# Memory attention weighs in three rounded products, keys split by ScalarE and GpSimd, probabilities in a ring of two

## The diff under test

Weighing becomes three products of rounded (fp32r) parts: high by high, low by high, high by low. The context lands in `nat_raw`; ScalarE rounds a chunk (128x2048) into `nat_hi`, and GpSimd subtracts in pieces of 128x1024 into `nat_lo`, which lies where `nat_raw` lies. Probabilities are no longer kept whole: ScalarE rounds each transposed chunk into a ring of two, and VectorE subtracts to give its low part. These splits are placed between VectorE's other steps, the order of TensorE's steps between the tiles changes, and the sixth block's weights wait for the last chunk's weighing.

```diff
-        ctx_nat, = place(0, ("ctx_nat", [P, KVT, D], F32))
-        pT, = place(64 * KB, ("pT", [P, KVT, T], F32))
+        nat_hi, nat_lo = place(0, ("nat_hi", [P, KVT, D], F32R), ("nat_lo", [P, KVT, D], F32R))
+        nat_raw, = place(64 * KB, ("nat_raw", [P, KVT, D], F32))
+        p_ring, = place(WORK + 4 * (TT * NKV + NKV + TT * CH + DT * D), ("p_ring", [P, 2, 2, CT, P], F32R))
...
                 e.wait_ge(m_scored, NCH + j + 1)
-                e.dma_start(ctx_nat[:, CT * j:CT * (j + 1), :], a["ctx"][:, CT * j:CT * (j + 1), :]).then_inc(ctx_in[j // 2], 16)
+                if j >= 4:
+                    e.wait_ge(nat_rounded, j - 3)
+                e.dma_start(nat_raw[:, CT * j:CT * (j + 1), :], a["ctx"][:, CT * j:CT * (j + 1), :]).then_inc(NAT_IN[j][0], 16)
...  turn(i, n)
                 if s >= 2:
-                    e.wait_ge(p_moved, s - 1)
+                    e.wait_ge(p_split, s - 1)
...  weigh_chunk(i, n)
-                for kt in range(CT * n, CT * (n + 1)):
-                    t = e.matmul(banks[4 + i][:], pT[:, kt, i * P:(i + 1) * P], ctx_nat[:, kt, :], start=(kt == 0), stop=(kt == KVT - 1))
-                if n == NCH - 1:
-                    t.then_inc(m_weighed, 1)
+                for c in range(CT):
+                    kt = CT * n + c
+                    if i == 0 and c % 2 == 0:
+                        e.wait_ge(nat_split, kt // 2 + 1)
+                    three = three_pass([((p_ring[:, s % 2, 0, c, :], p_ring[:, s % 2, 1, c, :]), (nat_hi[:, kt, :], nat_lo[:, kt, :]))])
+                    for m, (l, r) in enumerate(three):
+                        t = e.matmul(banks[4 + i][:], l, r, start=(kt == 0 and m == 0), stop=(kt == KVT - 1 and m == 2))
+                t.then_inc(m_weighed, 1)
...  TensorE, order
+            for n in range(NCH):
+                turn(0, n)
+                if n:
+                    weigh_chunk(0, n - 1)
+            weigh_chunk(0, NCH - 1)
+            turn_av(0)
+            turn(1, 0)
+            turn(1, 1)
+            project_out(0)
+            weigh_chunk(1, 0)
+            for n in range(2, NCH):
+                turn(1, n)
+                weigh_chunk(1, n - 1)
+            norm_turn(e, 4, 0, att_mem[1][5], av_bank(0))
+            weigh_chunk(1, NCH - 1)
...  ScalarE
+            def round_natural(j):
+                e.wait_ge(*NAT_IN[j])
+                e.copy(nat_hi[:, CT * j:CT * (j + 1), :], nat_raw[:, CT * j:CT * (j + 1), :]).then_inc(nat_rounded, 1)
...
                 store(1, j)
                 if 1 <= j <= QUARTERS:
                     exponentials4(0, j - 1)
+                if j >= 2:
+                    round_natural(j - 2)
+            round_natural(NCH - 2)
             for n in range(NCH):
                 move_back(0, n)
+                if n == 1:
+                    round_natural(NCH - 1)
...  VectorE
+            def split_p(i, n):
+                s = i * NCH + n
+                e.wait_ge(p_moved, s + 1)
+                e.tensor_tensor(p_ring[:, s % 2, 1], banks[s % 2][:].rearrange("p (c t) -> p c t", c=CT), p_ring[:, s % 2, 0].bitcast(F32),
+                                ALU.subtract).then_inc(p_split, 1)
...  keep_best(i), before the MAX8 group of chunk j
+                    if i == 1 and j == 2:
+                        split_p(0, 0)
+                    if i == 1 and j in (2, 4, 6):
+                        split_p(0, j // 2)
...  best_of_tile(i), before it and after round r
+                if i == 1:
+                    split_p(0, 4)
...
+                    if i == 1 and r in (1, 3, 5):
+                        split_p(0, 5 + r // 2)
...  mask_tile(i), after quarter n
+                    if i == 1 and n == 1:
+                        split_p(1, 0)
+                        split_p(1, 1)
...
+            keep_best(1)
+            best_of_tile(1)
+            scale_av(0)
+            mask_tile(1)
+            add_memory(0)
+            for n in range(2, NCH):
+                split_p(1, n)
+            scale_av(1)
+            add_memory(1)
...  GpSimd
+            def split_natural(u):
+                two = slice(2 * u, 2 * u + 2)
+                e.wait_ge(nat_rounded, u // 2 + 1)
+                e.tensor_tensor(nat_lo[:, two, :], nat_raw[:, two, :], nat_hi[:, two, :].bitcast(F32), ALU.subtract).then_inc(nat_split, 1)
+
+            for u in range(KVT // 2):
+                if u == 3:
+                    over_anywhere(0)
+                if u == 4:
+                    e.wait_ge(p_kept, QUARTERS)
+                split_natural(u)
+            over_anywhere(1)
...  weights of the sixth block
-            e.wait_ge(m_weighed, TT)
+            e.wait_ge(m_weighed, TT * NCH)
```

More of the change, by code:

```diff
@@ L1639, in build @@
         whole, = place(WORK + 4 * (TT * NKV + NKV + TT * CH + DT * D + 2 * DT * T + 64), ("whole", [P, NKV], F32))
-        ctx_nat, = place(0, ("ctx_nat", [P, KVT, D], F32))
-        pT, = place(64 * KB, ("pT", [P, KVT, T], F32))
-        NAT_IN = [max(value for b, value in [*landing.values(), (3, 0)] if b == n) + 32 for n in range(4)]
+        nat_hi, nat_lo = place(0, ("nat_hi", [P, KVT, D], F32R), ("nat_lo", [P, KVT, D], F32R))
+        nat_raw, = place(64 * KB, ("nat_raw", [P, KVT, D], F32))
+        p_ring, = place(WORK + 4 * (TT * NKV + NKV + TT * CH + DT * D), ("p_ring", [P, 2, 2, CT, P], F32R))
+        NAT_IN = [(ctx_in[j % 4], max(value for b, value in [*landing.values(), (3, 0)] if b == j % 4) + 16 * (1 + j // 4)) for j in range(NCH)]
+        nat_rounded, nat_split, p_split = sems("nat_rounded nat_split p_split")
         coef_raised, coef_ready, q4_projected, q4_rounded, q4_split = sems(
@@ L1717, in weigh_chunk @@
             def weigh_chunk(i, n):
-                e.wait_ge(p_moved, i * NCH + n + 1)
-                if i == 0 and n % 2 == 0:
-                    e.wait_ge(ctx_in[n // 2], NAT_IN[n // 2])
+                s = i * NCH + n
+                e.wait_ge(p_split, s + 1)
                 if i == 0 and n == 0:
                     e.wait_ge(m_stored, TT * NCH)
-                for kt in range(CT * n, CT * (n + 1)):
-                    t = e.matmul(banks[4 + i][:], pT[:, kt, i * P:(i + 1) * P], ctx_nat[:, kt, :], start=(kt == 0), stop=(kt == KVT - 1))
-                if n == NCH - 1:
-                    t.then_inc(m_weighed, 1)
+                for c in range(CT):
[6 more added lines that the diff above has]
+                t.then_inc(m_weighed, 1)
             def turn_av(i):
@@ L1754, in tensor_memory @@
             score_tile(1)
[L1755 to L1765, removed]
+            for n in range(NCH):
[13 more added lines that the diff above has]
+            weigh_chunk(1, NCH - 1)
             e.wait_ge(ln_xT, TT * 4 + 1)
-            e.wait_ge(p_moved, TT * NCH)
+            e.wait_ge(p_split, TT * NCH)
             project_qk(e, 1, range(4), 0, P)
@@ L1793, in move_back @@
                     e.wait_ge(m_scored, TT * NCH)
-                e.copy(pT[:, CT * n:CT * (n + 1), i * P:(i + 1) * P],
-                       banks[s % 2][:].rearrange("p (c t) -> p c t", c=CT)).then_inc(p_moved, 1)
+                if s >= 2:
+                    e.wait_ge(m_weighed, s - 1)
+                e.copy(p_ring[:, s % 2, 0], banks[s % 2][:].rearrange("p (c t) -> p c t", c=CT)).then_inc(p_moved, 1)
+            def round_natural(j):
+                e.wait_ge(*NAT_IN[j])
+                e.copy(nat_hi[:, CT * j:CT * (j + 1), :], nat_raw[:, CT * j:CT * (j + 1), :]).then_inc(nat_rounded, 1)
             def av_tile(i):
@@ L1819, in scalar_memory @@
                     exponentials4(0, j - 1)
+                if j >= 2:
+                    round_natural(j - 2)
+            round_natural(NCH - 2)
             for n in range(NCH):
                 move_back(0, n)
+                if n == 1:
+                    round_natural(NCH - 1)
                 if n >= NCH - QUARTERS:
                     exponentials4(1, n - NCH + QUARTERS)
+            av_tile(0)
             for n in range(NCH):
                 move_back(1, n)
-                if n == 2:
-                    av_tile(0)
             norm_move(e, 4, 0, av_bank(0))
@@ L1894, in mask_tile, with scale_av, add_memory @@
                 e.reciprocal(best(i, 15), best(i, 14)).then_inc(p_inverted, 1)
-            def av_tile(i):
-                e.wait_ge(m_weighed, i + 1)
+            def scale_av(i):
+                e.wait_ge(m_weighed, NCH * (i + 1))
                 e.wait_ge(p_inverted, i + 1)
                 e.tensor_scalar(av[:, i, :], banks[4 + i][:], best(i, 15), None, ALU.mult).then_inc(av_ready, 1)
+            def add_memory(i):
                 e.wait_ge(m_out, i + 1)
@@ L1906, in vector_memory @@
             split_q4(0)
[L1907 to L1912, removed]
+            keep_best(0)
+            best_of_tile(0)
+            mask_tile(0)
+            keep_best(1)
[7 more added lines that the diff above has]
+            add_memory(1)
         def find_coefficient(e):
@@ L1932, in gpsimd_memory, with over_anywhere @@
```

(4 more changed lines are left out.)

## The computation

```python
qkv = x @ W_qkv.T
Q = qkv[..., :D]
coef = (alpha * beta_q + (1.0 - alpha) * beta_k) * scale * tau
scores = coef * jnp.einsum('bsd,bnd->bsn', Q, K_mem)
scores = scores - jnp.max(scores, axis=-1, keepdims=True)
thr = jax.lax.top_k(scores, clip_k)[0][..., -1:]
scores = jnp.where(scores < thr, -jnp.inf, scores)
att = jax.nn.softmax(scores, axis=-1)
out = jnp.einsum('bsn,bnd->bsd', att, V_mem)
return out @ W_o.T
...
x = x + _L1_xattn_ref(_layernorm(x, axis=-1), ..., ctx_2048, ctx_2048, 54)
```

## Baseline

| | |
|---|---|
| measured, median of 3 | 1645.56 us (1644.67 to 1647.32) |
| span of the profiled execution | 1644.6 us |
| TensorE busy | 1614.1 us, 98% |
| VectorE busy | 1087.0 us, 66% |
| ScalarE busy | 689.6 us, 42% |
| GpSimd busy | 130.8 us, 8% |
| weighing matmuls (L1724), share of the chain that ended last | 3% |

### Profiler output for the unedited kernel

One profiled execution on the slowest core, in us unless ns is written; L12 is line 12 of the kernel. 1 busy time (PEld: TensorE's weight loads), 2 busy tenths in 40 slices (PEclk: granted clock), 3 DMA queues, 4 the chain that ended last, 5 costly groups with the idle time before them and its releaser, 6 DMA issues.

```text
span 1644.6 us, 22490 instructions
## 1 busy us (share of the span) xinstructions
PE 1614.1 (98%) x8722; PEld 1251.9 (76%) x8722; DVE 1087.0 (66%) x1733; ACT 689.6 (42%) x933; POOL 130.8 (8%) x218
## 2 busy tenths in 40 slices
PE   9999999999999999999999999999989999999998
PEld 8887888888888888888888888887757746554444
DVE  4445787777778777777777769999483741743333
ACT  4334454454445454444444446556231321322221
POOL 0001000000100000010000001111000000011110
PEclk9999999999999999999999999999999999999999
DMA  7876655554665555555545453335220516479994
GB/s 236 225 228 187 160 132 158 151 145 120 179 156 140 148 144 151 134 168 141 131 133 127 132 132 110 102 103 173 84 99 31 205 52 279 205 227 427 422 423 184
DMA packets 125513, 282.93 MB, mean 172 GB/s; under 512 B 7712, under 2 KB 83680, under 8 KB 119264
## 3 DMA queue, kind: packets, MB, share of 16 engines
q1 hardware_dynamic: 103104, 200.75, 38.7%
q0 software_dynamic: 22304, 80.75, 16.4%
HBM read 206.99 MB, written 74.48 MB: 171 GB/s over the span
## 4 chain that ended last, share of the span: by engine, by line
PE 83%; DVE 8%; DMA 3%; ACT 3%; issue 3%; SPq 0%; POOL 0%; DVEq 0%; ACTq 0%
PE bank L41 19%; PE bank L478 19%; PE bank L448 17%; PE bank L500 6%; PE bank L2105 5%; PE bank L1724 3%; PE bank L499 3%; PE bank L2144 2%; PE bank L2130 2%; DMA wk_raw<-in_wv 1%; PE bank L526 1%; PE bank L2134 1%; DVE e_parts L851 1%; DVE S L830 1%; PE bank L2090 1%
## 5 line engine op out<-in xcount | busy, mean ns | idle before, releaser
L478 PE MATMUL bank<-wv_parts,cT_hi 128*128 128x512 f32 x1024 | 333.8, 390 | 1.7 <-DMA wv_parts<-wv_dram 1.6
L478 PEld LDWEIGHTS bank<-wv_parts,cT_hi 128*128 128x128 f32 x1024 | 192.2, 188 | 42.4 <-DMA wv_parts<-wv_dram 2.0
L851 DVE TENSOR_TENSOR e_parts<-S,e_parts 128x1024 fp32r<-128x1024 f32 (+1 forms) x129 | 156.8, 1215 | 84.1 <-ACT e_parts L656 81.9
L448 PE MATMUL bank<-cT_hi,wk_hi 128*128 128x512 f32 x512 | 204.6, 400 | 1.2 <-DVE cT_lo L783 1.2
L448 PE MATMUL bank<-cT_lo,wk_hi 128*128 128x512 f32 x512 | 199.8, 390 | 0.0
L448 PE MATMUL bank<-cT_hi,wk_lo 128*128 128x512 f32 x512 | 199.7, 390 | 0.0
L647 ACT ACTIVATE S<-S 128x1024 f32<-128x1024 f32 (+1 forms) x129 | 135.9, 1053 | 152.0 <-DVE S L830 151.5
L478 PE MATMUL bank<-wv_parts,cT_lo 128*128 128x512 f32 x512 | 199.3, 389 | 0.0
L843 DVE TENSOR_TENSOR esum<-esum,S 128x512 f32<-128x512 f32 x210 | 145.0, 691 | 71.7 <-ACT S L647 68.1
L656 ACT CAST e_parts<-S 128x1024 fp32r<-128x1024 f32 (+1 forms) x129 | 134.8, 1045 | 134.5 <-PE bank L500 129.4
L803 DVE TENSOR_TENSOR mx<-mx,S 128x512 f32<-128x512 f32 x222 | 152.9, 689 | 13.1 <-ACT S L641 9.3
(11 more groups left out here) (289 smaller groups left out, 2591.9 us busy)
## 6 DMA issues: line engine op xcount, KB each, us to landing
w<-in_w_moe SPq DMA_DIRECT2D x32, 2304.0 KB, 15.9
v_dram<-v_out SPq DMA_DIRECT2D x112, 512.0 KB, 5.1
v_back<-v_dram POOLq DMA_DIRECT2D x110, 512.0 KB
ctx_nat<-in_ctx SPq DMA_DIRECT2D x8, 1024.0 KB, 4.6
ctx_raw<-in_ctxT SPq DMA_DIRECT2D x7, 1024.0 KB, 8.7
v_dram<-v_back SPq DMA_DIRECT2D x14, 512.0 KB, 4.5
v_late<-v_dram POOLq DMA_DIRECT2D x14, 512.0 KB
wv_parts<-wv_dram POOLq DMA_DIRECT2D x6, 1024.0 KB, 8.2
```

The lines of the kernel that those rows point to most:

```text
L448: t = e.matmul(banks[b][:], l, r, start=(c == 0 and m == 0), stop=(c == DT - 1 and m == 2))
L478: t = e.matmul(banks[b][:], l, r, start=(c == 0 and m == 0), stop=(c == DT - 1 and m == 2))
L851: e.tensor_tensor(lo, S[:, of_chunk(j, m), :], hi.bitcast(F32), ALU.subtract).then_inc(e_split, 1)
```

## On the chip

Slower: a run takes 1.1% more time than it did.

The kernel after takes 1664.36 us (median of 4, 1663.31 to 1664.88) beside 1646.44 us for the kernel before on the same chip: ratio 1.0109, interval 1.0097 to 1.0121, slower by about 18 us. The profiled execution spans 1662.6 us. TensorE's busy time falls from 1614.1 to 1610.7 us, GpSimd's rises from 130.8 to 168.8 us. From the end of the last weighing to the end of the span it is 269.2 us before (1375.45 to 1644.6) and 269.2 us after (1393.35 to 1662.6), so the loss lies ahead of that point.

The account below looks back on a forecast made before the run. TensorE was taken to set the time; -11.5 + 7 + 3 + about 2 us came to about zero. GpSimd and clock risks lifted the likeliest time a little above that, to 1649 us, range 1641 to 1659.

Parts of the forecast that it names:

- lower clock: On TensorE: an idle TensorE may be granted less clock; no size given, only lifting the likeliest time above the sum.
- ScalarE's order: On ScalarE: seven of eight key rounding copies, estimated 2 us each, precede the first probability chunk; TensorE weighs about 7 us later.
- GpSimd as a risk: On GpSimd: 128x1024 subtractions, unpriced by any row, end near 1341 us; tile 0's reduction stands behind three; no size summed.
- The rate: On GpSimd: a 128x1024 subtraction takes 2.3 us, supposing twice VectorE's rate.
- The saving on TensorE: In TensorE's weighing: twelve rounded matmuls replace eight, 2.72 against 3.44 us; 0.7 us saved a chunk, 11.5 us over sixteen.
- VectorE's own delay: On VectorE: it loses the same time and gets eight splits of 0.7 us; tile 1's mask moves from 1331.21 to near 1344 us.
- sum of about zero: Over the changed stretch: -11.5 + 7 + 3 + about 2 us of waits for splits between chunks.
- the waits between the tiles: On TensorE: done with tile 0 near 1342 us, it waits about 3 us for the scaling and the first quarter.

## Review

### Why the prediction was wrong

The prediction was 1649 us (1641 to 1659), near no change; measured were 1664.4 us, 18 us over the kernel before.

**The main cause of the measured outcome.** GpSimd's two partition reductions, 0.4 us each, stand in one queue with the new 2.35 us subtractions, and GpSimd changes its code between the two kinds of work. With the reductions alone replaced by a copy of a column, and all sixteen subtractions kept, the kernel took 1647.5 us, 2.9 us over the kernel before on the same chip: 15.0 of the 17.9 us are gone. With the subtractions alone cut short it took 1651.4 us (6.7 us over), with both 1646.1 us (1.4 us over). Each reduction gives VectorE its leave to mask; the first came at 1313.78 us instead of 1299.82, the second at 1357.63 instead of 1329.30. TensorE began to weigh at 1324.79 us instead of 1309.79 and stood idle from 1353.5 to 1360.4 us between the tiles. The loss adds up on TensorE: 15.0 us of later start, 6.9 us idle between the tiles, about 4 us of lower clock (1.7 in the first chunk, 2.3 between the tiles) and about 3 us of small waits, less the 10.9 us that the products save, make the 17.9 us by which the weighing ends later.

| | last score matmul starts | reduction (or copy), tile 0 | weighing starts | reduction (or copy), tile 1 | weighing ends |
|---|---|---|---|---|---|
| before | 1308.14 | 1299.82 | 1309.79 | 1329.30 | 1375.45 |
| after | 1308.48 | 1313.78 | 1324.79 | 1357.63 | 1393.35 |
| reductions left out | 1307.82 | 1305.32 | 1316.49 | 1342.82 | 1376.74 |
| subtractions short | 1306.25 | 1308.18 | 1319.17 | 1344.65 | 1378.50 |
| both | 1306.69 | 1300.70 | 1314.08 | 1340.45 | 1374.39 |
| both, ScalarE's order | 1306.14 | 1300.16 | 1310.98 | 1336.14 | 1370.04 |
| tile 0's reduction first | 1307.52 | 1299.20 | 1314.91 | 1351.56 | 1386.40 |

The profiled executions come to this stage up to 2.3 us apart, as the first column shows, so times of two rows are compared less that difference.

Two choices of order carry the late reductions on to TensorE, and no run tests them. The split of the first probabilities stands in VectorE's queue behind 2.9 us of MAX8 (1321.27 to 1324.06 us), while TensorE waits 5.42 us for it. And tile 0's scaling, which TensorE needs next, now stands behind tile 1's flag; before, it ran at 1340.64 us and TensorE did not wait for it.

**The step that failed: GpSimd as a risk and not a term.** The prediction wrote that tile 0's reduction "now stands behind three of them" and gave it no time. It put the end of the subtractions near 1341 us, "just as the last chunk of tile 0 wants them", and added nothing for GpSimd to its sum; they ended at 1351.8 us. It asked when TensorE wants the low parts, not when VectorE wants the reduction that stands behind them all. The rate was right (2.3 us estimated; thirteen took 30.60 us, 2.35 each). What it left out were the three changes of code, from one kind of work to the other: the work after them began 7.6, 7.0 and 5.6 us later (1306.2 to 1313.78, 1314.16 to 1321.16, 1352.00 to 1357.63). In the second of these VectorE's masks, which end at 1320.9 us, also lie, and every run that goes back to subtractions has them there. They are not all of the wait: with tile 0's reduction put ahead of all subtractions the masks ended at 1306.4 us and the first subtraction still began only at 1308.10, 8.5 us after the reduction. The sizes go with the DMA traffic: the changes to the reduction took 7.6 and 7.7 us while 350 to 392 GB/s were moved, and 5.6 and 5.7 us at 94 GB/s and less. That the traffic is what slows them is not shown. The trace before could not price the changes, as both of its own lay in idle stretches.

**The saving on TensorE was nearly right.** A chunk was to save 0.7 us, sixteen 11.5 us. Measured: 3.88 us a chunk before, 3.20 us after, 0.68 x 16 = 10.9 us.

**ScalarE's order was a real cost, and in the changed kernel it was hidden.** Seven rounding copies of the keys ahead of the first probabilities were to delay the first weighing by 7 us. In the changed kernel ScalarE was free at 1314.6 us (1315.5 to 1317 predicted) but then waited 3.95 us, since tile 0's mask came later still. With no reductions and short subtractions it shows: weighing began 5.7 us later than before, counted from the last score matmul, and moving three of the seven rounding copies behind the first probability move took the time from 1646.1 to 1642.8 us, 3.3 us.

**VectorE's own delay was about as foreseen.** Tile 1's mask was foreseen near 1344 us, from 1331.21, and came at 1360.23 us. With the reductions left out its flag came at 1343.04 us and the mask at 1345.73 us; the other 14 us or so are GpSimd's. So the prediction's sum of about zero describes the kernel without GpSimd's burden, 1.4 to 2.9 us over the kernel before. In part that is luck, as errors cancel: the start came 5.7 instead of 7 us late and the waits between the tiles came to 1.5 us (0.91 and 0.55, reductions left out) instead of 3, while the lower clock, which had no term, cost the first twelve products 2.7 us.

**The lower clock was named and not priced.** Windows of the changed kernel: start and end, length, then busy time and number of instructions for TensorE's matmuls, its weight loads, VectorE, ScalarE and GpSimd, then TensorE's granted clock, DMA share and GB/s.

```profile
1318.00:1324.00 6.00, 1.37 (x7) 0.97 (x5) 5.93 (x24) 2.97 (x3) 2.84 (x2) 0.50 0.00 0
1324.00:1330.00 6.00, 5.21 (x18) 4.20 (x19) 4.17 (x19) 0.07 (x1) 6.00 (x3) 0.64 0.00 0
1330.00:1336.00 6.00, 6.00 (x31) 4.91 (x30) 5.45 (x25) 1.10 (x2) 6.00 (x4) 1.00 0.00 0
...
1360.00:1368.00 8.00, 7.54 (x21) 4.46 (x21) 6.84 (x13) 1.76 (x3) 0.00 (x0) 0.63 0.00 1
```

After the first idle stretch (8.53 us) TensorE was granted 0.50, its 1.2 GHz level, from 1318 to 1324 us. After the second (6.89 us) the mean of 0.63 is 0.50 up to 1364 us and 1.00 from 1366 us: eight transposes took 1.97 us (0.88 at 2.4 GHz) and the output projection of tile 0 took 4.68 us instead of 3.43. That is 2.3 us on the chain. Here it follows from the late reductions, but it does not need them: with no reductions and short subtractions TensorE still stood idle ahead of the weighing, waiting for ScalarE, and its first twelve products took 5.49 instead of 2.76 us.

### What to carry to other kernels

When a small operation on an engine releases another engine's chain, price everything that will stand ahead of it in that engine's queue, not only whether the new work ends in time for its own consumer. On GpSimd, look at the sequencer's rows for changes of code between kinds of operations: one that fell into idle time before cost 5.6 to 8.5 us in these runs, each way, once the engine had steady work of another kind. Fewer products on the busiest engine brought nothing here while those releases came late. With the reductions left out and the subtractions cut short they still brought nothing (1.4 us over the kernel before) until ScalarE's copies were moved as well (1.9 us under it).

### What the runs showed of the hardware that was not expected

VectorE's 128x1 comparison of two SBUF operands, ahead of the reduction, lasted until GpSimd's running subtraction ended. The timelines of VectorE, kernel before and then kernel after:

```profile
1299.53 0.15 DVE L1877 TENSOR_TENSOR sc<-sc 128x1 f32<-128x1 f32 x1
```

```profile
1299.87 1.48 DVE L1911 TENSOR_TENSOR sc<-sc 128x1 f32<-128x1 f32 x1
...
1350.10 1.68 DVE L1911 TENSOR_TENSOR sc<-sc 128x1 f32<-128x1 f32 x1
```

It takes 0.15 us alone and ends with the subtraction in progress otherwise (1299.87 + 1.48 = 1301.35; the first 128x1024 subtraction ran for 2.4 us from 1298.91). With tile 0's reduction ahead of all subtractions it took 4.51 us for tile 1, up to the end of the last subtraction and so through two of them (1341.14 to 1345.65). The Trainium skill, "SBUF — State Buffer", section "Who interferes with whom", says that a VectorE instruction with two SBUF inputs contends with a GpSimd instruction that reads SBUF; the trace agrees. It cost the changed kernel nothing of its own, as the reduction stood behind the same subtractions in GpSimd's queue. The splits of the probabilities, with one input in PSUM, kept their 0.69 us beside the subtractions.
